# Value products moved ahead of a step's fourth round, two-tile pairing at the change of layers, and added products in the prologue of an attention kernel

### Which function is being tuned?

```python
# first layer, for each head; the second layer has one softmax and head width 32
s1 = einsum('bhqd,bhkd->bhqk', q1, k1) * scale + causal
s2 = einsum('bhqd,bhkd->bhqk', q2, k2) * scale + causal
aw = softmax(s1) - lam_full * softmax(s2)
attn = einsum('bhqk,bhkd->bhqd', aw, v) * (1.0 - LAMBDA_INIT)
x = x + attn_layer(xn) + ffn_layer(xn)
```

### What was edited?

These things differ.

1. The value products of step k (not k + 1) are issued in body step k, between its third and fourth round, where they were issued behind the fourth. The buffer of exponentials has four places for three, the last value products of a group fall into its own last body step, and the reading and turning of its second half move to the next group's first step.
2. In the steps where transposed scores of the first layer stand beside score units of the second, the rounds go in twos: two transposed scores of maps in different halves of the rows, their masks, and then the two score products (`two_beside`).
3. The first body step's value products are no longer issued ahead of the first group.
4. In the prologue `warm()` issues fp32 products of 128x128 by 128x128 of the first layer's values into the bank of the attention's output; nobody reads them. There are 16 at the start and 2 behind each of the 24 units that run with no transposed scores.
5. The masks are built in the weights block, stored to a DRAM scratch in both forms (13 DMAs, waited for at that block's end), and loaded by one DMA ahead of the first group's operands, where they were built in the attention block and halved by 12 DMAs behind the operands of two groups.
6. The order of the maps in the steps of point 2 differs.
7. The last group's second half is turned and divided behind all groups.

```diff
-PROBS = 3
+PROBS = 4
+SUM_ROUND = 3
+WARM_FIRST, WARM_UNIT = 16, 2
...
+        def beside_second(g, s):
+            last = layers[1].first - 1
+            return g == last or g == last - 1 and s >= OLD_STEPS + LAG
+        def map_of(g, s, e):
+            return PAIRS * (1 - e % 2) + e // 2 if beside_second(g, s) else (e + PAIRS) % MAPS
...
+            sp.dma_start(masks[:], masks_dram).then_inc(masks_loaded, 16)
             load(0)
             load(1)
-            sp.wait_ge(masks_ready, 3)
-            for h in range(2):
-                rows = slice(P // 2 * h, P // 2 * (h + 1))
-                for a in range(2):
-                    of = slice(P // 2 * a, P // 2 * (a + 1))
-                    sp.dma_start(ident_h[rows, a], ident_b[of]).then_inc(halves_ready, 16)
-                    sp.dma_start(mask_h[rows, a], mask_b[of]).then_inc(halves_ready, 16)
-                    sp.dma_start(future_h[rows, a], future_b[of]).then_inc(halves_ready, 16)
...
+            def warm():
+                values = layers[0].v.rearrange("p n e -> p (n e)")
+                nc.tensor.matmul(ps_o[:, 0:P], values[:, 0:P], values[:, P:2 * P], start=True, stop=True)
...
+            def two_beside(step, n, unit):
+                for part in range(2):
+                    for j in range(PAIRS):
+                        scores_t(*step, PAIRS * n + j, part)
+                    for a in range(2):
+                        for j in range(PAIRS):
+                            future_masks(*step, PAIRS * n + j, part, a)
+                for j in range(PAIRS):
+                    beside(None, j, unit)
...
             def body(g):
                 for k in range(NS):
-                    step, old = scored_step(g, k), summed_step(g, k)
+                    step = scored_step(g, k)
                     for n in range(PER_STEP):
                         unit = unit_at(g, PER_STEP * k + n)
+                        if g and k == 0 and n == PER_STEP - 1:
+                            turn_out(g - 1, 1)
+                        if step and unit and beside_second(*step):
+                            two_beside(step, n, unit)
+                            if n == PER_STEP - 1 and SUM_ROUND < MAPS:
+                                pv(g, k)
+                            continue
                         for j in range(PAIRS):
-                            if k == NS - 1 and n == PER_STEP - 1 and j == 0:
-                                turn_out(g, 1)
+                            if PAIRS * n + j == SUM_ROUND:
+                                pv(g, k)
                             beside(step, PAIRS * n + j, unit)
+                    if SUM_ROUND == MAPS:
+                        pv(g, k)
                     if k == ROWS_STEP and g + 1 < GROUPS:
                         turn_rows(g + 1)
-                    if old:
-                        pv(*old)
                     if k == OUT0_STEP:
                         turn_out(g, 0)
-            pe.wait_ge(halves_ready, 192)
+            pe.wait_ge(masks_loaded, 16)
+            for _ in range(WARM_FIRST):
+                warm()
             for n in range(UNITS_G):
                 for j in range(PAIRS):
                     beside(None, j, (0, n))
+                for _ in range(WARM_UNIT):
+                    warm()
             turn_rows(0)
             for n in range(EARLY - PAIRS * LAG):
                 for j in range(PAIRS):
                     beside(None, j, (1, n))
+                for _ in range(WARM_UNIT):
+                    warm()
...
-            pv(0, 0)
             for g in range(GROUPS):
                 body(g)
+            turn_out(GROUPS - 1, 1)
```

In the weights block, new:

```diff
+            sp.wait_ge(masks_ready, 3)
+            sp.dma_start(masks_dram[:, 0:3], masks[:]).then_inc(masks_stored, 16)
+            for n in range(3):
+                for h in range(2):
+                    for half in range(2):
+                        of = slice(P // 2 * half, P // 2 * (half + 1))
+                        sp.dma_start(masks_dram[P // 2 * h:P // 2 * (h + 1), 3 + 2 * n + half],
+                                     masks[of, n]).then_inc(masks_stored, 16)
+            sp.wait_ge(masks_stored, 16 * 13)
```

More of the change, by code:

```diff
@@ L60, in f32, with weights_block @@
     return ap.bitcast(F32)
-def weights_block(nc, ins, w0, w1, wp, ident, xin, x_loaded):
+def weights_block(nc, ins, w0, w1, wp, ident, masks_dram, xin, x_loaded):
     with ExitStack() as ctx:
@@ L78, in weights_block @@
         a = sb("a_rows", [P, KT, RK])
+        masks = sb("masks", [P, 3, P], BF16)
         woa = sb("woa_heads", [P, KT, P // D1, RK])
@@ L85, in weights_block @@
         woa_zeroed = sem("woa_zeroed")
+        masks_zero = sem("masks_zero")
+        masks_ready = sem("masks_ready")
+        masks_stored = sem("masks_stored")
         ident_zeroed = sem("ident_zeroed")
@@ L114, in _ @@
             pool.wait_ge(ident_ready, 1)
+            nc.gpsimd.memset(masks[:, 1], 0.0).then_inc(masks_zero, 1)
+            nc.gpsimd.memset(masks[:, 2], 0.0).then_inc(masks_zero, 1)
+            nc.gpsimd.tensor_copy(masks[:, 0], ident[:]).then_inc(masks_ready, 1)
+            pool.wait_ge(masks_zero, 2)
+            nc.gpsimd.affine_select(out=masks[:, 1], in_=masks[:, 1], compare_op=ALU.is_ge, fill=NEG,
+                                    base=0, pattern=[[-1, P]], channel_multiplier=1).then_inc(masks_ready, 1)
+            nc.gpsimd.affine_select(out=masks[:, 2], in_=masks[:, 2], compare_op=ALU.is_ge, fill=NEG,
+                                    base=0, pattern=[[1, P]], channel_multiplier=-1).then_inc(masks_ready, 1)
         @block.tensor
@@ L741 @@
 EARLY = 10
-LAST_OLD_STEP = (UNITS_G - EARLY) // PER_STEP - 1
-OUT0_STEP, ROWS_STEP = LAST_OLD_STEP, LAST_OLD_STEP + 1
+OLD_STEPS = (UNITS_G - EARLY) // PER_STEP
+OUT0_STEP, ROWS_STEP = OLD_STEPS - 1, OLD_STEPS
 class Layer:
@@ L758, in __init__, with attention_block @@
         self.q_scr, self.k_scr, self.v, self.out = q_scr, k_scr, v, out
-def attention_block(nc, layers, ones_rows, neg_lambda, ident):
+def attention_block(nc, layers, ones_rows, neg_lambda, ident, masks_dram):
     GROUPS = layers[1].first + layers[1].groups
@@ L802, in attention_block @@
         kst = sb("k_stack", [P, RING, MAPS, S], F32R)
[L803 to L808, removed]
+        masks = sb("masks", [P, 9, P], BF16)
+        ident_b, mask_b, future_b = masks[:, 0], masks[:, 1], masks[:, 2]
+        ident_h, mask_h, future_h = masks[:, 3:5], masks[:, 5:7], masks[:, 7:9]
         vst = sb("v_stack", [P, 2, MAPS, QB, 32])
@@ L824, in attention_block @@
         loaded = [sem(f"loaded{u}") for u in range(RING)]
-        masks_zero = sem("masks_zero")
-        masks_ready = sem("masks_ready")
-        halves_ready = sem("halves_ready")
+        masks_loaded = sem("masks_loaded")
         v_zeroed = sem("v_zeroed")
@@ L852, in unit_of @@
             return n % PAIRS, n // PAIRS
-        def map_of(e):
-            return (e + PAIRS) % MAPS
+        def beside_second(g, s):
[3 more added lines that the diff above has]
+            return PAIRS * (1 - e % 2) + e // 2 if beside_second(g, s) else (e + PAIRS) % MAPS
         def scored_step(g, k):
             g1, s = (g, k + LAG) if k + LAG < NS else (g + 1, k + LAG - NS)
-            return (g1, s) if g1 < GROUPS else None
-        def summed_step(g, k):
-            g1, s = (g, k + 1) if k + 1 < NS else (g + 1, 0)
             return (g1, s) if g1 < GROUPS else None
@@ L998, in score_masks @@
                 rows = slice(P // 2 * h, P // 2 * (h + 1))
-                left, right = (ident_h[rows, a], mask_h[rows, a]) if lay.tiles == 2 else (ident_b[:], mask_b[:])
+                left, right = (ident_h[rows, a], mask_h[rows, a]) if lay.tiles == 2 else (ident_b, mask_b)
                 mm = nc.tensor.matmul(ps_s[:, bank_s + j, to:to + P], left, right, start=False, stop=a == lay.tiles - 1)
@@ L1025, in scores_t @@
                 keys, cols = slice(jk * P, (jk + 1) * P), slice(q0, q0 + width)
-                n, m = UNITS_T * g + MAPS * s + e, map_of(e)
+                n, m = UNITS_T * g + MAPS * s + e, map_of(g, s, e)
                 if s == 0 and e == 0 and part == 0:
@@ L1046, in future_masks @@
                 n, to = UNITS_T * g + MAPS * s + e, STEPS[s][part][4]
-                h = map_of(e) // 2
+                h = map_of(g, s, e) // 2
                 rows = slice(P // 2 * h, P // 2 * (h + 1))
-                left, right = (ident_h[rows, a], future_h[rows, a]) if lay.tiles == 2 else (ident_b[:], future_b[:])
+                left, right = (ident_h[rows, a], future_h[rows, a]) if lay.tiles == 2 else (ident_b, future_b)
                 mm = nc.tensor.matmul(ps_t[:, n % BANKS, to:to + P], left, right, start=False, stop=a == lay.tiles - 1)
@@ L1077, in pv @@
                         mm = nc.tensor.matmul(ps_o[32 * m:32 * m + 32, HALF - width:HALF],
-                                              vst[:, g % 2, m % lay.kmaps, j, :], probs[:, t % PROBS, m, lo:lo + width],
```

(23 more changed lines are left out.)

### What does the profiler show before the change?

The page is one execution under the profiler, slowest core; times in us unless marked ns, Lnnn a source line. Parts: engine busy times, 40 slices in busy tenths (PEclk is TensorE's granted clock), DMA queues, the critical chain, the costliest instruction groups (busy, mean ns, idle before and its releaser), DMA issues. The chain is left out here.

```text
span 2460.4 us, 42741 instructions
## 1 busy us (share of the span) xinstructions
PE 2218.1 (90%) x16776; PEld 1464.4 (60%) x16776; DVE 1500.3 (61%) x1933; ACT 1050.1 (43%) x1900; POOL 255.3 (10%) x217
## 2 busy tenths in 40 slices
PE   3798785999999999999999999999977899999999
PEld 3677664555555555554555544555556788888887
DVE  4877872777777777777777723666516433443443
ACT  3343331366666666666666623555641111110110
POOL 1533440000000000000000000000000111111111
PEclk9898887699999999999999956999989899999999
DMA  4343537033333333333333522352054000000001
GB/s 168 137 171 146 191 141 145 9 44 45 45 45 45 45 45 45 45 45 45 45 45 45 110 53 45 71 111 62 8 206 162 27 26 26 26 26 26 26 1 68
DMA packets 96584, 173.41 MB, mean 70 GB/s; under 512 B 31674, under 2 KB 44474, under 8 KB 95434
## 3 DMA queue, kind: packets, MB, share of 16 engines
q1 hardware_dynamic: 96420, 171.10, 29.0%
HBM read 108.17 MB, written 60.85 MB: 69 GB/s over the span
## 5 line engine op out<-in xcount | busy, mean ns | idle before, releaser
L1123 ACT ACTIVATE att_probs<-att_scores_t 128x512 f32<-128x512 f32 x1440 | 787.4, 600 | 567.5 <-PE att_scores_t L1050 348.3
L987 PE MATMUL att_scores<-att_k_stack,att_q_stack 48*128 48x512 f32 (+5 forms) x1920 | 729.2, 427 | 47.4 <-DMA att_future_halves<-att_future_b 25.6
L1037 PE MATMUL att_scores_t<-att_q_stack,att_k_stack 50*128 50x512 f32 (+5 forms) x1920 | 739.7, 429 | 32.9 <-ACT att_probs L1123 32.6
L1160 DVE TENSOR_REDUCE att_neg_tops<-att_scores 128x2 f32<-128x1024 f32 x480 | 567.9, 1222 | 205.7 <-PE att_scores L987 136.9
L1037 PEld LDWEIGHTS att_scores_t<-att_q_stack,att_k_stack 50*128 50x128 f32 (+1 forms) x1920 | 356.6, 191 | 327.6 <-ACT att_probs L1123 207.5
L1163 DVE TENSOR_REDUCE att_neg_tops<-att_scores 128x8 f32<-128x1024 f32 x240 | 293.3, 1225 | 207.1 <-PE att_scores L1000 203.9
L987 PEld LDWEIGHTS att_scores<-att_k_stack,att_q_stack 48*128 48x128 f32 (+1 forms) x1920 | 361.2, 194 | 91.4 <-DVE att_neg_tops L1163 28.6
L1077 PE MATMUL att_out<-att_probs,att_v_stack 128*32 128x512 f32 (+3 forms) x3840 | 396.2, 508 | 0.0
L1635 PE MATMUL ps_gate_up<-ht_all,win 128*128 128x512 f32 x1536 | 366.1, 391 | 15.9 <-DVE win L1711 15.9
L1635 PEld LDWEIGHTS ps_gate_up<-ht_all,win 128*128 128x128 f32 x1536 | 289.9, 189 | 76.5 <-issue 16.2
L1050 PE MATMUL att_scores_t<-att_future_halves,att_ident_halves 64*128 64x128 bf16 x2048 | 301.9, 225 | 0.0
(11 more groups left out here) (135 smaller groups left out, 1927.4 us busy)
## 6 DMA issues: line engine op xcount, KB each, us to landing
q_parts<-q_parts SPq DMA_DIRECT2D x48, 512.0 KB, 2.7
att_q_stack<-q_parts SPq DMA_DIRECT2D x192, 128.0 KB
k_parts<-q_parts SPq DMA_DIRECT2D x24, 512.0 KB, 3.0
att_k_stack<-k_parts SPq DMA_DIRECT2D x192, 64.0 KB
att_q_stack<-q_parts SPq DMA_DIRECT2D x24, 512.0 KB
att_k_stack<-k_parts SPq DMA_DIRECT2D x24, 512.0 KB
h_parts<-ht SPq DMA_DIRECT2D x16, 512.0 KB, 3.3
ht_all<-h_parts SPq DMA_DIRECT2D x2, 4096.0 KB, 24.2
```

Source lines behind the costliest of these rows:

```text
L987: mm = nc.tensor.matmul(ps_s[:, bank_s + j, to:to + width], q, k, start=True, stop=diagonal is None)
L1037: mm = nc.tensor.matmul(ps_t[:, n % BANKS, to:to + width], k, q, start=True, stop=diagonal is None)
L1123: nc.scalar.activation(probs[:, s % PROBS, map_of(e)], ps_t[:, n % BANKS], ACT.Exp, scale=layer_of(g).scale).then_inc(exped, 1)
L1160: nc.vector.tensor_reduce(tops[:, par, maps, to], ps_s[:, bank:bank + 2], AX.X, ALU.max, negate=True).then_inc(freed, 1)
```

### What were the times without the change?

| | before |
|---|---|
| median of 3 runs | 2460.55 us (2458.29 to 2461.34) |
| the profiled execution's own time | 2462.22 us |
| its span in the profile | 2460.4 us |
| PE, matmuls | 2218.1 us busy, 90% |
| DVE | 1500.3 us, 61% |
| ACT | 1050.1 us, 43% |
| mean granted TensorE clock | 0.944 |

### What happened to the run time?

Slower: a run takes 3.2% more time than it did.

The changed kernel takes 2541.28 us (median of 4 runs, 2540.37 to 2545.33) against 2460.95 us of the kernel before beside it: 80 us more, a ratio of 1.0324 with a 95% interval of 1.0297 to 1.0351. It is slower; the forecast was 2466 us.

What follows compares the result with a forecast made beforehand. No engine was taken as full; two rings of banks, freed by ScalarE and VectorE, held TensorE. 2460.5 + 65 + 10 - 62 - 12 + 1 = 2462.5, put at 2466 us for possible clock loss, range 2405 to 2525.

Steps and rivals of the forecast that it cites:

- That the value products inside an open pair lengthen the steps: Attention: value products inside the second pair of score banks delay its return; 65 us in the first layer, 10 in the second.
- That the wait for an exponential in the fourth unmasked round would be hidden: First layer's attention: value products ahead of the fourth round hide its wait, 0.20 us idle, about 0.4 us of delay.
- That the pairing would keep the clock at the change of layers and save 62 us: Where both layers' scores alternate: joined half-height products give full clock, 62 us less; only some 25 less if it stays low.
- That the prologue would gain 12 us: Prologue: masks loaded first start TensorE some 7 us sooner; added products probably raise the clock, 5 us more.
- the 1 us for the masks' stores: Ahead of the prologue: storing the masks and waiting for the stores costs 1 us.
- The strongest way to the other side: First layer's steady state: VectorE's ring binds in few steps, costing 15 us instead of 75; time about 2405 us.

### Why was the prediction wrong?

The forecast was 2466 us with a range of 2405 to 2525 and about even chances for faster and slower; measured were 2541.28 us, above the range. The main cause of the outcome is the place of the value products. Ahead of the fourth round they stand inside the second pair of score banks; the pair closes late, and the next step's third round gets it back 1.85 us after the fourth round, while only two short rounds stand between to cover that. It costs 3.6 to 3.9 us in each group of the first layer (34.67 us against 30.8 and 31.0 in turn), nearly all of the 111.2 us that 29 groups lost (3.3 of them are a group at half clock), and 16.7 us in the second layer. With them put back behind the fourth round, and all else as changed, the kernel took 2390.3 us, 151 us less; with VectorE's reductions cut from 1.22 to 0.69 us and the value products left in place, a group took 30.40 us.

- **That the value products inside an open pair lengthen the steps: right in mechanism, too small in size.** The forecast had 2.2 us a group, 65 us in the first layer and 10 in the second; measured were 3.8, 111 and 17. This is the largest failed step: 53 us of the error. Two things were mis-sized. The pair's return was put at 1.7 us after the fourth round and is 1.85 us (821.23 to 823.08 us), 2.22 us behind a round with two masks (808.98 to 811.20 us). And two steps were thought to get shorter by 0.3 us each. Measured in one group, from fourth round to fourth round:

| body step | before, us | changed, us | difference |
|---|---|---|---|
| 1 | 2.96 | 3.59 | +0.63 |
| 2 | 3.00 | 3.22 | +0.22 |
| 3 | 3.46 | 4.08 | +0.62 |
| 4 | 3.39 | 4.29 | +0.90 |
| 5 | 4.07 | 3.88 | -0.19 |
| 6 | 2.66 | 3.28 | +0.62 |
| 7 | 2.80 | 3.39 | +0.59 |
| 8 and 0 | 8.70 | 8.94 | +0.24 |
| sum | 31.04 | 34.67 | +3.63 |

  Five steps lengthen by 0.59 to 0.90 us, near the 0.4 to 0.8 foreseen, but only one shortens, by 0.19.

- **That the wait for an exponential in the fourth unmasked round would be hidden: wrong in part.** It moved to the third round of the next step: TensorE idles 0.23 us before the transposed product at 822.42 us, and then waits on for the score banks.

- **That the pairing would keep the clock at the change of layers and save 62 us: right.** The stretch took 63.0 us less, at full clock. With the paired steps alone put back to the usual form the clock was 0.50 there again and the stretch took 185.4 us and not 111.3. The Trainium skill (TensorEngine Tiling (Array Packing), Key Properties) says that a change of tiling mode drains TensorE. The traces agree at this place: where rounds of 50 and of 96 rows alternate, each product waits out the one before it (1410.49, 1410.92 us in the kernel before, at full clock: 0.43 us apart, where unmasked rounds within one mode are 0.24 to 0.34 us apart). In the changed kernel two products of 50 rows start together and two of 96 rows follow, so the changes are half as many:

```profile
1546.48 0.51 PE L1054 MATMUL att_scores_t<-att_q_stack,att_k_stack 50*128 50x512 f32 x2
1546.92 0.73 PE L999 MATMUL att_scores<-att_k_stack,att_q_stack 96*128 96x512 f32 x2
1547.58 0.65 PE L1054 MATMUL att_scores_t<-att_q_stack,att_k_stack 50*128 50x512 f32 x2
```

- **That the prologue would gain 12 us: wrong in sign.** The masks did better than foreseen: the first score product came at 405.09 us and not at 418.36, 13 us sooner, where 7 were forecast. But the added products did not hold the clock up. Behind the first 16 it was 1.00 from 400 to 406 us, where it was 0.50 without them, but from 410 to 480 us it was 0.50 while TensorE was shown busy for 69.0 of 70 us. And the forecast put their own time at nothing. Two of them take 1.15 us at half clock, and TensorE had no such gap to give: an unmasked unit took 2.30 us in place of 1.27, and the 24 units 27.8 us longer, of which 26.5 are the added products' own time. The 2nd copy of maxima came 18.0 us later than before; without the added products it came 8.6 us sooner than before (477.32 against 485.90 us), so they cost 26.6 us there. The kernel without them took 2516.5 us, 25 us less. This is the other failed step: 29 us, as 11 less were forecast (with the 1 us for the masks' stores) and 18 more measured. The first score products, before and changed:

```profile
418.36 0.79 PE L987 MATMUL att_scores<-att_k_stack,att_q_stack 48*128 48x512 f32 x1 [25.57 <-DMA att_future_halves<-att_future_b]
```

```profile
405.09 0.50 PE L999 MATMUL att_scores<-att_k_stack,att_q_stack 48*128 48x512 f32 x1 [3.52 <-DMA att_k_stack<-one_rows_scratch]
```

- **The strongest way to the other side**, a ring that binds in few steps and costs 15 us in place of 75, did not come: in seven of the nine steps of a group TensorE idled until a reduction ended.

The forecast's account ended at +2 us and the spans' at +83.1. The 81 us between them are 46.2 in the first layer's steady state, 6.7 in the second layer, 29.0 in the prologue and what lies ahead of it, less 1.0 at the change of layers, and 0.2 behind the last copy.

What stays open: with the value products behind the fourth round a group takes 30.31 us on average and not 30.95 as in the kernel before. Which of the other edits (value products one step later, the fourth place for exponentials, the later turning) gives these 0.64 us was not tested. Nor was the kernel that would follow from all this, with the value products behind the fourth round and without the added products.

### What carries over to other kernels?

When a long piece of work is moved on an in-order engine, write down which buffers are open across it: a ring's turnaround starts when a buffer closes, so put long work between a buffer's closing and its next use, never between its opening and its closing. Ahead of the fourth round the same 1 us of value products made the kernel 151 us slower than behind it, and ahead of the third only 46 us. Work added to keep a clock up costs its own time wherever the engine has no idle time to give, here 26.5 us for 23 pairs, so write that down as a term first. Whether it helps is judged by the clock of the profile's windows, not by the engine's busy share.

### What did the runs show of the hardware that was not expected?

- TensorE can be shown as busy for 10.00 of 10 us and have half clock: from 440 to 450 us in the changed kernel, and at the change of layers without the pairing (20.00 of 20 us at 0.50). In the same kernels the steady state of the first layer is busy for 92% and has 1.00. A gapless record of matmuls did not decide the clock. Products of 96 and 98 rows in sequence, or of 48 and 50 rows at the same time, went with the full one in the steady state of both layers.
- Two fp32 products of 128x128 by 128x128 behind each of 24 units did not raise the clock from 0.50. It rose at about 488 us, and at about 462 us without the added products, both times after transposed scores had joined the score products (the first exponentials are in the windows 470 to 480 us and 440 to 460 us). In the changed kernel's profile it then fell once more, to 0.50 from 505.5 to 515.5 us. The kernel without the pairing, whose instructions are the same up to there, stayed at 1.00, so this fall isn't fixed by the instructions. Windows of the changed kernel:

```profile
480.00:488.00 8.00, 8.00 (x70) 5.49 (x70) 2.70 (x3) 3.23 (x6) 0.00 (x0) 0.50 0.00 0
488.00:505.00 17.00, 15.38 (x159) 7.98 (x159) 11.99 (x17) 10.55 (x20) 0.00 (x0) 0.99 0.00 1
505.50:515.50 10.00, 10.00 (x52) 3.74 (x44) 5.33 (x5) 4.63 (x9) 0.00 (x0) 0.50 0.25 48
```

- Lying in different halves of the rows was not enough for score products to overlap: four of two unmasked units, the two halves in turn and each unit's two products in the same half, took 2.35 us at half clock, and two of one unit 1.15 us by themselves. At full clock a transposed score product in one half and a score product in the other start together (both at 821.23 us).
